# Mixture of experts in a decoder layer: which engine makes two of the pieces of low weights, and when

### What does this kernel compute?

```python
N_EXPERTS, TOP_K, HIDDEN = 4, 2, 768
probs = softmax(xf @ gate)
w, idx = top_k(probs, TOP_K)
w = w / sum(w)
comb = einsum('nk,nke->ne', w, one_hot(idx, N_EXPERTS))
for e in range(N_EXPERTS):
    h = silu(xf @ w1[e]) * (xf @ w3[e])
    out = out + comb[:, e:e + 1] * (h @ w2[e])
```

### Which lines change?

Piece 3 (the first up piece of the second expert) goes from VectorE's list to GpSimd's, of which it becomes the first. Piece 2 (the down piece of the first expert) is made by VectorE ahead of the low part of the first x instead of behind it. The two pieces that VectorE makes inside the slots (6 and 9) stay at the ends of slots 0 and 1, and the counts that TensorE waits for follow from the lists.

```diff
-        BY_VECTOR = (0, 1, 2, 3, 6, 9)
+        BY_VECTOR = (0, 1, 2, 6, 9)
         BY_POOL = [i for i in range(len(PIECES)) if i not in BY_VECTOR]
-        FIRST_LOWS = 4
+        FIRST_LOWS = 3
...
             low_piece(0)
             low_piece(1)
+            low_piece(2)
             x_low(0)
-            low_piece(2)
-            low_piece(3)
             for n in range(SLOTS + 1):
```

### Where does the old version spend its time?

The page is one execution under the profiler, slowest core; times in us unless marked ns, Lnnn a source line. Parts: engine busy times, 40 slices in busy tenths (PEclk is TensorE's granted clock), DMA queues, the critical chain, the costliest instruction groups (busy, mean ns, idle before and its releaser), DMA issues. The chain is left out here.

```text
span 1326.4 us, 24036 instructions
## 1 busy us (share of the span) xinstructions
PE 1145.7 (86%) x7686; PEld 930.1 (70%) x7686; DVE 886.0 (67%) x2743; ACT 696.0 (52%) x1803; POOL 376.5 (28%) x453
## 2 busy tenths in 40 slices
PE   5888988889899888889987889898874689999997
PEld 3676776657677666677776657677763568888886
DVE  5776857767585687676756767675687865555554
ACT  4737828653585484547728563683675123323322
POOL 2305512040143201214421040242200383333332
PEclk9898998989999898999999989899897599999999
DMA  7016500010562001026400010661701012212221
GB/s 261 1 41 149 130 18 1 1 64 1 120 152 49 17 2 64 1 62 148 109 17 1 8 57 3 149 142 43 285 2 35 12 22 40 41 33 41 36 38 24
DMA packets 45768, 80.29 MB, mean 61 GB/s; under 512 B 8560, under 2 KB 18288, under 8 KB 45136
## 3 DMA queue, kind: packets, MB, share of 16 engines
q1 hardware_dynamic: 37488, 69.19, 19.4%
q0 software_dynamic: 6720, 9.18, 4.2%
q10 hardware_dynamic: 1440, 0.39, 0.1%
HBM read 28.01 MB, written 8.78 MB: 28 GB/s over the span
## 5 line engine op out<-in xcount | busy, mean ns | idle before, releaser
L869 POOL TENSOR_TENSOR b_pp<-b_pp,b_rc 128x512 f32<-128x512 f32 x128 | 133.0, 1042 | 248.1 <-DVE b_rc L1090 248.1
L1051 ACT ACTIVATE b_pp<-b_pp,b_nm 128x256 f32<-128x256 f32 x256 | 127.9, 501 | 37.5 <-DVE b_nm L1084 36.4
L1084 DVE CUSTOM_DVE_ANT_0 b_pp<-bank,mask 128x256 f32<-128x256 f32 x256 | 97.9, 421 | 60.3 <-PE bank L915 59.4
L1602 DVE CUSTOM_DVE_ANT_0 c_pp<-bank,const 128x128 f32<-128x128 f32 (+1 forms) x256 | 79.7, 354 | 49.9 <-PE bank L1356 48.8
L1904 ACT ACTIVATE e_th<-bank 128x512 f32<-128x512 f32 x35 | 21.0, 601 | 153.8 <-PE bank L100 153.8
L1790 POOL DMA_INDIRECT out<-e_ys,e_ids x35 | 56.4, 1612 | 144.9 <-DVE e_ys L2033 144.8
L98 PE MATMUL bank<-e_up_low,e_xh 128*128 x210 | 90.1, 429 | 7.7 <-DVE e_xl L206 6.1
L913 PE MATMUL bank<-k_low_twice,b_qst 128*128 128x256 f32 x256 | 74.0, 312 | 14.7 <-DMA b_qst<-b_ql 13.1
L1365 PE MATMUL bank<-const,c_pp 128*128 128x128 f32 x384 | 68.6, 292 | 18.7 <-ACT c_pp L1523 11.8
L100 PE MATMUL bank<-e_up_high,e_xh 128*128 x210 | 84.3, 401 | 0.0
L99 PE MATMUL bank<-e_up_high,e_xl 128*128 x210 | 83.7, 399 | 0.0
(11 more groups left out here) (415 smaller groups left out, 3615.7 us busy)
## 6 DMA issues: line engine op xcount, KB each, us to landing
b_kst<-b_kh SPq DMA_DIRECT2D x128, 128.0 KB, 2.3
k_low_twice<-b_kl SPq DMA_DIRECT2D x128, 128.0 KB, 2.3
b_qst<-b_ql SPq DMA_DIRECT2D x64, 128.0 KB, 2.4
raw_up<-in_w SPq DMA_DIRECT2D x4, 768.0 KB, 10.1
raw_down<-in_w SPq DMA_DIRECT2D x4, 768.0 KB, 11.9
XN<-in_x SPq DMA_DIRECT2D x5, 512.0 KB, 3.2
context<-in_ctxT SPq DMA_DIRECT2D x4, 512.0 KB, 5.6
mask<-in_mask SPq DMA_DIRECT2D x4, 512.0 KB, 6.4
```

Source lines behind the costliest of these rows:

```text
L869: pool.tensor_tensor(pp[:, n % PB], pp[:, n % PB], rc[:, n % PB].unsqueeze(2).to_broadcast([P, QT, S]), ALU.mult).then_inc(s["probs_normal ...
L1051: act.activation(pp[:, n % PB, qt, :], pp[:, n % PB, qt, :], ACT.Exp, bias=nm[:, n % PB, qt:qt + 1], scale=-1.0, accum_out=sums[:, n % PB, ...
L1084: dve.tensor_tensor_reduce(out=pp[:, n % PB, qt, :], in0=S2[n % 2][:, qt * S:(qt + 1) * S], in1=mask[:, b * QT + qt, :], scale=-1.0, scala ...
L1602: dve.tensor_tensor_reduce(out=pp[:, n % PB, w], in0=SB[n % 3][:, w], in1=causal[:, (QT - 1 - qt) * P:QT * P], scale=-AD ** -0.5, scalar=3 ...
```

### How long did it take before?

| | us |
|---|---|
| median of 3 runs | 1335.28 (1331.49 to 1336.55) |
| profiled execution, time | 1328.2 |
| profiled execution, span | 1326.4 |
| TensorE busy | 1145.7 (86%) |
| VectorE busy | 886.0 (67%) |
| ScalarE busy | 696.0 (52%) |
| GpSimd busy | 376.5 (28%) |

### Faster or slower?

Change in run time: +0.39%.

| | before | changed |
|---|---|---|
| median | 1332.43 us (20 runs) | 1338.88 us (20 runs) |
| range | 1330.0 to 1338.3 us | 1334.15 to 1343.15 us |
| ratio, 95% interval | | 1.0039 (1.0026 to 1.0051) |
| profiled execution, time | 1328.2 us | 1340.89 us |

The change made the kernel slower by 0.39%, 5.2 us of 1332. That is by the ratio; the two medians lie 6.4 us apart, and the times of each kernel spread over 8 to 9 us.

What follows compares the result with a forecast made beforehand. VectorE's and GpSimd's chains bind the expert stage's start; slot 1's 4 us gain is mostly lost, as GpSimd's 3.45 us more meets 3.30 less wait, 1 to 2 back, about 1 lost: about 1 us less, 1334.3 us, range 1330 to 1338.

Steps and rivals of the forecast that it cites:

- within 0.5%: Whole kernel: time within 0.5% of the kernel before, chance 0.92; faster by over 0.5% had 0.05, slower 0.03.
- the third piece (piece 2): VectorE, before the first x: the first expert's down weights fit into 2.71 us of idle time, instead of taking 7.41.
- slot 1 starts about 4 us earlier: TensorE, slot 1: its weights are there at about 1061 to 1062, so it starts about 4 us earlier, mostly not kept.
- GpSimd's extra 3.45 us: GpSimd before slot 3: six pieces instead of five, 3.45 us more, against a 3.30 us wait that falls away.
- fewer overlaps: GpSimd before slot 3: meeting VectorE's pieces less often may give 1 to 2 us back.
- the gather beside VectorE's third piece: GpSimd, expert stage start: a gather lengthened by VectorE's third piece may cost about 1 us.
- The strongest way to slower: GpSimd's six pieces meet VectorE's badly, slot 3 comes some 3 us late, TensorE's first matmuls slow: about 1338.5 us.

### Why was the prediction wrong?

The forecast was 1334.3 us, about 1 us less than the 1335.28 us given for the kernel before, within 1330 to 1338; the changed kernel took 1338.88 us, 0.39% or 5.2 us more than the kernel before. The change stayed within 0.5%, which was held most likely, but it went the other way and ended above the range.

**The main cause of the loss is the place where GpSimd's extra piece ended up: behind its first scatter, as the second of two pieces that slot 3 waits out.** In the changed kernel slot 3 starts 12.1 us after the first rows are scaled, in the kernel before 8.7 us; the 3.4 us between them are one GpSimd piece (3.4 to 3.5 us). With only the order of the two pieces behind the scatter exchanged, so that the piece for slot 3 comes first, the changed kernel took 1.0001 of the time before (0.9985 to 1.0017) instead of 1.0039. That is some 5 us: besides the piece, the longer wait cost clock. After 4.06 us of idle time TensorE ran slot 3 at a mean granted clock of 0.81, with its first matmuls 0.43 us apart, the lower of its two levels (1.2 GHz), and slot 3 took 1.6 us longer; after the 1.57 us of the kernel before it stayed at 1.00, 0.23 us apart (2.4 GHz). And with piece 3 given to GpSimd but piece 2 left where it was, the kernel took 1.0043 of the time before (1.0027 to 1.0059), the whole loss; with piece 2 moved and piece 3 left with VectorE, 0.9991 (0.9980 to 1.0003).

**Why the earlier start of slot 1 did not pay for it** is a second cause, by itself worth more (0.0056 of the time, some 7 us, against 0.0038): VectorE's next piece ran into GpSimd's. The kernel before had such a collision too, in front of slot 1; the change moved it to the end of slot 0. There that piece took 7.56 us, held until two GpSimd pieces were over; the low hidden parts of slot 0 stood behind it, TensorE waited 4.32 us for them and then ran slot 0's down product at a granted clock of 0.50, and the first rows were scaled 1.6 us later than before although slot 1 had started 3.5 us earlier. With that piece made ahead of the first x, where it takes 1.75 us, the kernel took 0.9983 of the time before (0.9971 to 0.9995); with that and the exchanged order, 0.9945 (0.9927 to 0.9963).

Point by point:

- That the third piece (piece 2) fits into VectorE's idle time before the first x, and the x comes no later: right. It took 1.75 us instead of 7.41, and 0.98 us of idle time were left.
- That slot 1 starts about 4 us earlier: right, 3.5 us.
- That GpSimd's extra 3.45 us would be set against the 3.30 us that it had waited before its first scatter: wrong, and this is the step that failed. The sum took GpSimd's six pieces for one uninterrupted run. The loop gives GpSimd two pieces in slot 0 and then the scatter, whatever the list holds; the list grew at its front, so every later piece slid back by one, and piece 8 (the down piece of the third expert) went behind the scatter, ahead of the piece that slot 3 needs. The wait grew to 8.08 us, and the whole extra piece came after it. Even with VectorE's late piece made early, where the wait did shrink to 0.95 us, slot 3 came 12.1 us after the first scaled rows.
- That fewer overlaps would give 1 to 2 us back: right for GpSimd, whose first four pieces were done 20.7 us after its first gather instead of 23.8; but this time went into the wait before the scatter. The prediction priced overlap by the GpSimd piece that had taken 5.04 us, and did not move VectorE's remaining piece with the earlier slot. That piece came to stand beside two GpSimd pieces, and there it was VectorE that paid, 7.56 us against 2.51 in the profile before.
- That the gather beside VectorE's third piece might cost about 1 us more: it took 1.34 us instead of 0.95.
- The strongest way to slower was put at 1338.5 us, slot 3 some 3 us late and its first matmuls slowed. The end of the chain was right (slot 3 came 5.0 us late, at the lower clock); that GpSimd's pieces would be the lengthened ones was not: they took 3.4 to 3.5 us each. That the time comes so close to 1338.88 is in part luck: it is 3.2 us above the 1335.28 us of three runs, while the kernel before had a median of 1332.43 us over twenty.

The Trainium skill, page SBUF — State Buffer, section Who interferes with whom, says that a VectorE instruction with two inputs in SBUF contends with a GpSimd instruction that reads SBUF, and that the one that comes second is blocked and not merely slowed. The traces agree that VectorE is blocked: the pieces, with both inputs in SBUF, took 7.56 us beside two GpSimd pieces and 15.60 us beside four, while the product with one input in PSUM took 0.69 us in the midst of one. On which comes second they agree less: the piece of 15.60 us is recorded as starting 0.33 us ahead of the first of the four, while a gather of GpSimd's still ran, and was held all the same.

What stays open: GpSimd kept VectorE out through two and four pieces in a row, but in the one profile of the kernel before VectorE's piece at the end of slot 0 got in between two of them (2.51 us, while the GpSimd piece behind took 5.04). In the profiles of the five other kernels that make this piece there it was held, also in the one in which GpSimd's list is that of the kernel before (6.96 us), so this profile may not be typical of the kernel before. Why it got in, and in how many executions, no run here shows. It may be why the timed differences lie up to 2.4 us lower than those between the traces (with the exchanged order alone 1.3 us by the traces, 0.1 us timed).

### What carries over to other kernels?

When a piece is moved to another engine's list, follow each later piece of that list to its new place between the engine's waits: work put ahead of a wait pays only if the loop really runs it there, and a list that grows at the front pushes its tail behind the next wait. And when a chain is made to start earlier, look up what its later instructions will then run beside; here the collision that was removed from the first slot came back at its end.

### What was not expected of the hardware?

A VectorE subtraction with both inputs in SBUF is, as a rule, not let in between GpSimd's pieces. In seven cases of the traces it was held for the whole of two GpSimd pieces in a row (6.95 to 8.61 us) and in one for four (15.60 us), and each time it ended about 1.6 us after the last of them, the time of the piece alone. Once, in the profile of the kernel before, it got in between two (2.51 us).
